# Seven block products for eight in the feed-forward of a cross-attention block

### What is the reference?

```python
x = q_x + out @ Wo.T + bo                 # attention, residual: called x2 in the kernel
h = jax.nn.silu(x @ W1.T + b1)            # W1: 2048 x 512
x = x + h @ W2.T + b2                     # W2: 512 x 2048
```

### Which lines change?

The feed-forward now handles batches in pairs: two batches side by side make a right-hand side of two column blocks, and features and weights are cut into two halves, so that each layer is a set of 2x2 by 2x2 block products. The first pair is computed plainly, with eight block products of each set (768 matmuls, as many as two batches took before). While it runs, the weights of one set after another are loaded raw, GpSimd makes four sums of weight blocks (S1 to S4), ScalarE and VectorE split all of it into high and low, and the seven left-hand factors are stored to scratch tensors in device memory.

The other three pairs use Winograd's form of Strassen's product: seven block products of 6 matmuls for each set (42 in place of 48), 672 matmuls a pair, 2,784 in the whole feed-forward. In exchange the sums of blocks have to be made. In the first layer the partial results in PSUM are copied out (z1, w, z2 by ScalarE), and added up by VectorE between TensorE's passes over the same bank. In the second layer VectorE and GpSimd make the sums of hidden blocks, ScalarE and VectorE split each of 56 right-hand factors a pair through a ring of four places, and VectorE adds the output blocks up in place (`keep`, `finish`). The left-hand factors no longer stay in SBUF: for each pair they are read back from the scratch tensors through a ring of eight slots of 0.5 MB. Residuals and outputs go through `y_buf`. The loop over batches is written out.

```diff
+ADD_AT = {"S1": (4, 0, 1, "add"), "S3": (7, 2, 0, "subtract"), "S2": (6, 4, 2, "subtract"), "S4": (5, 3, 6, "subtract")}
+FORM_AT = {"21": 0, "22": 1, "11": 2, "12": 3}
...
+LEFT = {4: 0, 1: 1, 2: 2, 5: 3, 3: 4, 6: 5, 7: 6}
+IN_A, IN_B = {2: 0, 5: 1}, {4: 0, 1: 1, 3: 2, 6: 3, 7: 4}
+DOWN = [1, 5, 6, 2, 7, 3, 4]
+UNITS = len(DOWN) * QUADS
...
+T_FROM = {1: 0, 5: 0, 6: 0, 2: 2, 7: 1, 3: 3, 4: 2}
+X_FROM = {1: (0, 0), 5: (0, 0), 6: (0, 0), 2: (0, 1), 4: (0, 1), 7: (1, 0)}
...
+    w1_scr = nc.dram_tensor("w1_scratch", [QUADS, P, 7, 512], F32).ap()
+    w2_scr = nc.dram_tensor("w2_scratch", [7, P, QUADS, 512], F32).ap()
...
+            def store_prepared(n):
+                sp.wait_ge(prep_lo, 2 * (n + 1))
+                place = w1_scr[n] if n < QUADS else w2_scr[:, :, n - QUADS, :].rearrange("j p n -> p j n")
+                if n + 2 < 2 * QUADS:
+                    load_raw(n + 2)
+                sp.dma_start(place, stage[n % 2][:, 1:8, :].bitcast(F32)).then_inc(prep_stored[n % 2], 16)
...
+            def load_c(p, c):
+                slot, _ = loads["C", p, c]
+                i, at = DOWN[c // 4], 2 * (c % 4)
+                sp.dma_start(ring[:, slot, :].bitcast(F32), w2_scr[LEFT[i], :, at:at + 2, :].rearrange("p u n -> p (u n)")).then_inc(ring_loaded[slot], 16)
...
+                for c in range(8, CHUNKS2):
+                    sp.wait_ge(t_used, UNITS * before + 2 * (c - 8) + 2)
+                    load_c(p, c)
...
+            def add(c, name):
+                to, a, b, how = ADD_AT[name]
+                return pool.tensor_tensor(comb[c][:, to, :], comb[c][:, a, :], comb[c][:, b, :], ALU.add if how == "add" else ALU.subtract)
...
+            def prepare(n):
+
+                pool.wait_ge(raw_loaded[n % 2], 32 * (n // 2 + 1))
+                add(n % 2, "S1").then_inc(prep_add, 1)
+                add(n % 2, "S3").then_inc(prep_add, 1)
+                pool.wait_ge(prep_add, 4 * n + 1)
+                add(n % 2, "S2").then_inc(prep_add, 1)
+                pool.wait_ge(prep_add, 4 * n + 3)
+                add(n % 2, "S4").then_inc(prep_add, 1)
...
+                base = UNITS * (p - 1)
+                for u in range(QUADS):
+                    pool.wait_ge(r_ready, base + 4 * QUADS + 2 * u + 1)
+                    pool.wait_ge(t2_done, QUADS * (p - 1) + u + 1)
+                    pool.tensor_tensor(h[:, u, 2, :], h[:, u, 2, :], h[:, u, 0, :], ALU.subtract).then_inc(t4_done, 1)
...
-                        pe.wait_ge(h_ready, b * FT + f + 1)
-                            mm = product(acc2[o][:, :], w2_hi[:, o * P:(o + 1) * P], w2_lo[:, o * P:(o + 1) * P],
-                                         h_hi[:, f % 2, :], h_lo[:, f % 2, :], f == 0, f == FT - 1)
...
-            def ffn(b):
-                first = is_at(b, 0)
-                for m in range(FT + 1):
-                    if m < FT and not (first and m < 3):
...
+            for u in range(QUADS):
+                if u == QUADS - 1:
+                    up_high(0, 0)
+                if u > 0:
+                    prepare_high(u + 1, 0)
+                for q in range(2 if u == 0 else 0, 4):
...
+                        for k in range(2):
+                            form, t = stage[u % 2][:, FORM_AT[f"{half + 1}{k + 1}"], :], 2 * j + k
+                            mm = product(bank[SET[j][m]][:, :], form[:, o * P:(o + 1) * P], form[:, 256 + o * P:256 + (o + 1) * P],
+                                         up_hi[t], up_lo[t], u + k == 0, u + k == QUADS)
...
+                form = stage[u % 2][:, FORM_AT[f"{r + 1}{k + 1}"], :]
+                columns = slice(kk * NQ, (kk + 1) * NQ)
+                mm = product(out[:, :], form[:, kk * P:(kk + 1) * P], form[:, 256 + kk * P:256 + (kk + 1) * P],
+                             x0_place(k, j, 0)[:, columns], x0_place(k, j, 1)[:, columns], k + kk == 0, k + kk == 2)
...
+            def left_times_right(p, u, i, out, start):
+
+                for kk in range(2):
+                    hi, lo = left1(p, u, i, 0, kk), left1(p, u, i, 1, kk)
+                    columns = slice(kk * NQ, (kk + 1) * NQ)
+                    mm = product(out[:, :], hi, lo, x_place(p, i, 0)[:, columns], x_place(p, i, 1)[:, columns],
+                                 start and kk == 0, kk == 1, not start)
+                return mm
...
+            def up_unit(p, n):
+
+                i, u = DOWN[n // QUADS], n % QUADS
+                before = p - 1
+                outs = z_bank if i in (5, 3) else w_bank if i == 2 else y_bank
+                if n % 2 == 0:
+                    wait_ring(("C", p, n // 2))
...
+                pe.wait_ge(r_ready, UNITS * before + n + 1)
+                t = n % T_RING
+                for o in range(2):
+                    mm = product(outs[o][:, :], left2(p, n, 0, o), left2(p, n, 1, o), t_hi[p % 2][:, t, :], t_lo[p % 2][:, t, :],
+                                 u == 0 and i in (1, 5, 2), u == QUADS - 1, i in (6, 7, 3, 4))
+                mm.then_inc(t_used, 1)
...
+            for p in range(1, PAIRS):
+                p5(p, 0)
+                p2(p, 0)
...
+                    left_times_right(p, u, 1, x, True).then_inc(x_mm, 1)
+                    pe.wait_ge(z1_copied, q + 1)
+                    if u == 0:
+                        pe.wait_ge(xr_ready, 7 * p)
+                    left_times_right(p, u, 3, z_bank[u % 2], False).then_inc(p3_mm, 1)
+                    pe.wait_ge(c_done, 3 * q + 1)
+                    left_times_right(p, u, 6, x, False).then_inc(x_mm, 1)
+                    if u + 1 < QUADS:
+                        p5(p, u + 1)
+                    else:
+                        up_unit(p, 0)
+                    pe.wait_ge(c_done, 3 * q + 2)
+                    left_times_right(p, u, 7, x, False).then_inc(x_mm, 1)
+                    if u + 1 < QUADS:
+                        p2(p, u + 1)
+                    else:
+                        up_unit(p, 1)
+                    pe.wait_ge(c_done, 3 * q + 3)
+                    left_times_right(p, u, 4, x, False).then_inc(x_mm, 1)
+                for n in range(2, UNITS):
+                    up_unit(p, n)
 
...
+            def prepare_high(n, half):
+
+                if half == 0:
+                    act.wait_ge(raw_loaded[n % 2], 32 * (n // 2 + 1))
+                    if n >= 2:
+                        act.wait_ge(prep_stored[n % 2], 16 * (n // 2))
+                    if n >= QUADS + 2:
+                        act.wait_ge(up_used, 2 * (n - QUADS - 1))
+                    elif n >= 2:
+                        act.wait_ge(x0_mm, 4 * (n - 1))
+                else:
+                    act.wait_ge(prep_add, 4 * (n + 1))
+                part = slice(4 * half, 4 * half + 4)
+                act.activation(stage[n % 2][:, part, 0:256], comb[n % 2][:, part, :], ACT.Copy).then_inc(prep_hi, 1)
...
+            def up_high(u, j):
+
+                if u == 0 and j == 1:
+                    act.wait_ge(x0_mm, 4 * QUADS - 1)
+                if u > 0:
+                    act.wait_ge(up_used, 2 * (u - 1) + j + 1)
+                for t in (2 * j, 2 * j + 1):
+                    act.wait_ge(h_done, 4 * u + T_QUARTERS[t] + 1)
+                    act.activation(up_hi[t], h[:, u, T_QUARTERS[t], :], ACT.Copy).then_inc(up_hi_done, 1)
...
+            def copy_z1(p, u):
+                q = QUADS * (p - 1) + u
+                act.wait_ge(p5_mm, q + 1)
+                if q > 0:
+                    act.wait_ge(c_done, 3 * q)
+                act.activation(z1_copy, z_bank[u % 2][:, :], ACT.Copy).then_inc(z1_copied, 1)
...
+            def t_high(p, n):
+
+                i, u = DOWN[n // QUADS], n % QUADS
+                before = p - 1
+                if n >= T_RING:
+                    act.wait_ge(t_used, UNITS * before + n - T_RING + 1)
+                elif n == 0:
+                    act.wait_ge(p2_mm, QUADS * p)
+                if i in (5, 6, 7, 4):
+                    ready = {5: t1_done, 6: t2_done, 7: t3_done, 4: t4_done}[i]
+                    act.wait_ge(ready, QUADS * before + u + 1)
+                else:
+                    act.wait_ge(h_done, 32 * p + 4 * u + {1: 1, 3: 3, 2: 4}[i])
+                act.activation(t_hi[p % 2][:, n % T_RING, :], h[:, u, T_FROM[i], :], ACT.Copy).then_inc(t_hi_done, 1)
...
+            for p in range(1, PAIRS):
+                copy_z1(p, 0)
+                copy_w(p, 0)
...
+                    silu(u, 0, h[:, u, 0, :])
+                    act.wait_ge(p3_mm, q + 1)
+                    if q > 0:
+                        act.wait_ge(c_done, 3 * q - 1)
+                    act.activation(z2_copy, z_bank[u % 2][:, :], ACT.Copy).then_inc(z2_copied, 1)
...
+            def prepare_low(n, half):
+
+                dve.wait_ge(prep_hi, 2 * n + half + 1)
+                part = slice(4 * half, 4 * half + 4)
+                dve.tensor_tensor(stage[n % 2][:, part, 256:512], comb[n % 2][:, part, :], stage[n % 2][:, part, 0:256].bitcast(F32),
```

(234 more changed lines are left out.)

506 lines of the change are left out of this document (381 added, 125 removed).

### Where does the old version spend its time?

The page is one execution under the profiler, slowest core; times in us unless marked ns, Lnnn a source line. Parts: engine busy times, 40 slices in busy tenths (PEclk is TensorE's granted clock), DMA queues, the critical chain, the costliest instruction groups (busy, mean ns, idle before and its releaser), DMA issues.

```text
span 1127.5 us, 16231 instructions
## 1 busy us (share of the span) xinstructions
PE 1107.1 (98%) x5516; PEld 897.2 (80%) x5516; DVE 537.1 (48%) x1016; ACT 412.9 (37%) x1414; POOL 203.1 (18%) x201
## 2 busy tenths in 40 slices
PE   7899999999999999999999999999999999999998
PEld 6677777777777777888888888888888888888887
DVE  5886877877878674434124114124114224114222
ACT  3268887887878882321111111111111111111110
POOL 5525445455455330000000000000000000000000
PEclk8999999999999999999999999999999999999999
DMA  7433233232331433233003003002002001101000
GB/s 219 161 136 107 72 120 103 88 120 63 118 129 54 148 113 112 94 131 113 1 1 112 0 0 112 0 0 110 1 0 79 32 0 74 37 0 48 27 0 37
DMA packets 49541, 80.98 MB, mean 72 GB/s; under 512 B 21035, under 2 KB 21035, under 8 KB 47467
## 3 DMA queue, kind: packets, MB, share of 16 engines
q1 hardware_dynamic: 49515, 80.65, 21.4%
HBM read 49.57 MB, written 22.68 MB: 64 GB/s over the span
## 4 chain that ended last, share of the span: by engine, by line
PE 89%; DVE 6%; ACT 3%; issue 1%; DMA 1%; POOL 0%; SPq 0%; DVEq 0%; ACTq 0%; POOLq 0%
PE bank L416 26%; PE bank L418 25%; PE bank L417 25%; PE bank L543 5%; PE bank L563 4%; PE bank L581 2%; ACT probs L758 2%; PE bank L427 2%; DVE x_tok L803 2%; DVE probs_t L803 1%; DVE neg_max L908 1%; ACT q_pair L709 1%; DMA probs_t<-in_ctx 1%; DVE q_pair L824 0%; DVE stats L791 0%
## 5 line engine op out<-in xcount | busy, mean ns | idle before, releaser
L728 ACT ACTIVATE h_f<-bank,vec 128x512 f32<-128x512 f32 x128 | 88.2, 690 | 581.7 <-PE bank L418 581.7
L886 DVE CAST h_hi<-h_f 128x512 fp32r<-128x512 f32 x128 | 54.6, 426 | 473.3 <-ACT h_f L728 471.2
L758 ACT ACTIVATE probs<-bank,neg_max 128x120 f32<-128x120 f32 x512 | 178.3, 364 | 63.1 <-DVE neg_max L908 61.2
L416 PE MATMUL bank<-x_hi,w_hi 128*128 128x512 f32 x512 | 199.7, 390 | 0.0
L418 PE MATMUL bank<-x_lo,w_hi 128*128 128x512 f32 x512 | 199.2, 389 | 0.0
L417 PE MATMUL bank<-x_hi,w_lo 128*128 128x512 f32 x512 | 199.2, 389 | 0.0
L416 PE MATMUL bank<-h_hi,w_hi 128*128 128x512 f32 x512 | 199.2, 389 | 0.0
L417 PE MATMUL bank<-h_hi,w_lo 128*128 128x512 f32 x512 | 199.2, 389 | 0.0
L418 PE MATMUL bank<-h_lo,w_hi 128*128 128x512 f32 x512 | 199.2, 389 | 0.0
L397 POOL TENSOR_TENSOR probs<-probs,row_inv 128x480 f32<-128x480 f32 x128 | 127.2, 994 | 200.1 <-DVE row_inv L893 199.9
L908 DVE TENSOR_REDUCE neg_max<-bank 128x4 f32<-128x480 f32 x128 | 83.6, 653 | 62.9 <-PE bank L543 60.9
(11 more groups left out here) (100 smaller groups left out, 1307.1 us busy)
## 6 DMA issues: line engine op xcount, KB each, us to landing
x_tok<-in_x SPq DMA_DIRECT2D x8, 1024.0 KB, 5.4
xT_now<-in_xT SPq DMA_DIRECT2D x8, 1024.0 KB, 4.9
x_scratch<-x_out SPq DMA_DIRECT2D x32, 256.0 KB, 2.1
x_in<-x_scratch SPq DMA_DIRECT2D x8, 1024.0 KB, 5.2
w_raw<-in_w SPq DMA_DIRECT2D x32, 256.0 KB, 2.9
x_res<-x_in SPq DMA_DIRECT2D x8, 1024.0 KB, 4.5
out_y<-w_raw SPq DMA_DIRECT2D x32, 256.0 KB, 2.1
k_pair<-k_scratch SPq DMA_DIRECT2D x128, 60.0 KB, 2.0
```

What stands on the lines that cost most here:

```text
L416: pe.matmul(out, hi, moving_hi, start=start, stop=False)
L728: act.activation(h_f[:, m % 2, :], hidden_bank(b, m)[:, :], ACT.Silu, bias=vec[:, V_B1 + m:V_B1 + m + 1]).then_inc(silu_done, 1)
L758: e = act.activation(probs[:, g % 2, t, h * NK:(h + 1) * NK], s_bank[s % 2][:, h * NK:(h + 1) * NK], ACT.Exp, bias=neg_max[:, g % 2, c:c + ...
L886: dve.tensor_copy(h_hi[:, m % 2, :], h_f[:, m % 2, :]).then_inc(hhi_done, 1)
```

### How long did it take before?

| what | value |
|---|---|
| time, median of 3 runs | 1129.94 us (1128.89 to 1133.47) |
| the profiled execution's own time | 1129.48 us |
| its span in the profile | 1127.5 us |
| mean granted TensorE clock | 0.995 of full speed |
| TensorE matmul (PE) busy | 1107.1 us, 98% of the span |
| VectorE (DVE) busy | 537.1 us, 48% |
| ScalarE (ACT) busy | 412.9 us, 37% |
| GpSimd (POOL) busy | 203.1 us, 18% |
| moved by DMA | 80.98 MB, mean 72 GB/s |
| chain that ended last | PE 89%, DVE 6%, ACT 3% |

### Did it help?

The edit saved 4.5% of the run time.

| kernel | time, median | ratio to the kernel before (95% interval) | span |
|---|---|---|---|
| before | 1130.56 us | | 1127.5 us |
| changed | 1079.31 us (1078.28 to 1080.57) | 0.9545 (0.9521 to 0.9568) | 1078.0 us |

The change makes the kernel 51 us faster, 5 us less than was forecast; 49.5 us of it show in the two profiled spans. The windows of the changed kernel answer to the earlier trace rows; the columns are the same.

The account below looks back on a forecast made before the run. The prediction took TensorE, busy without a gap, to bound the feed-forward: 1130 us less 65 for the removed matmuls, plus about 9 for stalls, start and end, gives 1074 us, range 1065 to 1092.

Parts of the forecast that it names:

- 288 matmuls fewer: Feed-forward, three pairs: 96 fewer matmuls in each, at 0.2265 us, take 65.2 us off the path that sets the end.
- stalls inside the three pairs: Feed-forward, three pairs: added work that does not quite fit beside TensorE costs 2 to 3 us on each pair.
- after the last matmul: End of the kernel: the last output block is stored in one piece, costing 1 us.
- the start: Start of the new feed-forward: the first weights wait for GpSimd's sums, costing 1 us.
- 2 x 0.69 = 1.38 us: Second layer, first sixteen units: VectorE's split and sum, plus gaps, against TensorE's 1.36 us; the ring of four absorbs most.
- The strongest counter-case: Weight reloads in the pairs: at only 200 GB/s a pair takes 181 us; kernel near 1160 us; chance of slower 0.07.
- DMA's limit near 305 GB/s: Weight reloads in the pairs: about 305 GB/s available against 240 GB/s needed, so loading stays hidden behind the eight slots.

### Why was the prediction right in direction and 5 us too low?

**Main cause: 288 matmuls fewer on an engine that hardly ever waits.** The kernel is faster because each of three pairs of batches issues 96 matmuls fewer, and in that stretch TensorE is the only thing that sets the pace: 288 x 0.2265 us = 65.2 us. With the eighth product issued again and all else kept, the time went from 1079.3 to 1143.1 us, 63.8 us up (one execution), and TensorE issued 2,250 matmuls in 510 us, the rate of the kernel before (2,252). The span shows 49.5 us of these 65.2; the rest was given back elsewhere:

| where | predicted | measured in the spans |
|---|---|---|
| 288 matmuls removed | -65.2 us | -65.2 us |
| stalls inside the three pairs | 6 to 9 us | 0.7 us |
| last attention batch, ahead of the feed-forward | 1 us | 11.1 us (39.1 to 50.2 us) |
| after the last matmul | 1 us | 1.3 us (3.4 to 4.7 us) |
| ahead of the last batch, in code that the change leaves alone | 0 | 1.9 us |
| left over | | 0.7 us |

That the time came out only 5 us off is in part luck: two terms were wrong in opposite directions, the stalls by 5 to 8 us too much and the start by 10 us too little.

**The sums, splits and copies fit, better than forecast.** The forecast gave 2 to 3 us of stalls to each pair, because it added up two recorded lengths of VectorE, 2 x 0.69 = 1.38 us, for each unit of six matmuls in the second layer, which takes TensorE 1.36 us. That step was wrong: the records overlap, as those of matmuls do. VectorE's splits and sums, one after the other without a wait, start 0.60 us apart (start, length, engine, line):

```profile
699.38 0.69 DVE L1467 TENSOR_TENSOR h<-h 128x512 f32<-128x512 f32 x1
699.98 0.68 DVE L1458 TENSOR_TENSOR region<-h,region 128x512 fp32r<-128x512 f32 x1
700.59 0.68 DVE L1467 TENSOR_TENSOR h<-h 128x512 f32<-128x512 f32 x1
701.19 0.68 DVE L1458 TENSOR_TENSOR region<-h,region 128x512 fp32r<-128x512 f32 x1
```

So a split and a sum take 1.20 us, less than TensorE's 1.36, and VectorE gains on TensorE where the forecast had it fall behind: the split that ended at 697.06 us was taken up at 697.64, the next one, ended at 698.26, at 699.00. In the 20 us in which VectorE looks fullest (19.92 us busy, 34 operations) TensorE is busy for all 20 us (90 matmuls):

```profile
700.00:720.00 20.00, 20.00 (x90) 16.57 (x89) 19.92 (x34) 9.27 (x15) 0.00 (x0) 1.00 1.00 384
```

The only wait of TensorE in the three pairs is one of 0.7 us, at 632.0 us, for a load of first-layer weights that was issued at 618.1 us and took 13.8 us to land.

**The step that failed was the start: 1 us was given to it, and it took 11.** The forecast looked for the danger at GpSimd's sums of the first weights. They were done in time: TensorE waits for none of them. What it left out is that the last attention batch now has to split the x2 of both batches of the first pair on VectorE (before, of one batch), between operations that attention waits for, and from a load that is issued late. TensorE's waits in this batch, 4.8, 1.8 and 0.3 us, and at most 3.4 us by the clock make up 10.3 of the 11.1 us. Two things bring them about:

- *The load.* Its issue stands in one queue behind the load of V (the attention values), which waits for products of the batch before. It went out at 393.75 us; VectorE, which works in order, came to it at 396.0 us and stood for 4.70 us, and with it the maximum, the exponentials and the scores: 4.79 us without work for TensorE. With the load issued ahead of V's the batch shrank from 50.2 to 45.3 us and the kernel took 1073.4 us, 5.9 us less.
- *The place of the splits.* With the load early, 6.2 of the 11.1 us were still there: more than 2 us of splitting in each of slots 6 and 7 (the batch has 16 steps, slots 0 to 15) made the inverse of the row sums late, GpSimd's normalisation after it, and TensorE waited 1.51 us for that. With the load left late and the splits moved to slots 9, 10, 13 and 14 the batch took 40.6 us, and the kernel 1070.5 us, 8.8 us less, though TensorE then stood 2.48 us at slot 15 for the second batch's split.

Part of either loss is the clock. Over the 20 us from 400 us on, in which the 4.79 us wait lies, the granted clock of TensorE is 0.83, where it was 1.00 before (0.50, from 404.7 to 411.6 us, right behind the wait); that is at most 0.17 x 20 us = 3.4 us of full-speed work. With the load early, the mean over 374 to 415 us is 0.96; with the splits moved it stays at 1.00. The Trainium skill describes this pattern (page "TensorE: Matmul & The Clock Gate", section "HAM oscillation — how this bites in real kernels"): a wait for data lets the clock drop, and the matmuls behind the wait run slow. The trace agrees: the first four score matmuls after the 4.79 us take 1.21 us, against about 0.7 for four at the full clock. Not every wait does it: behind the 2.48 us at slot 15 the clock stayed at 1.00. The two remedies were not tried together, so what they would give at once is open.

**The strongest counter-case, reloads limited by DMA to 200 GB/s, was far off.** In that case a pair would have taken 181 us in place of 152. The forecast itself put DMA's limit near 305 GB/s, by dividing the 186 GB/s of the first 60 us by a busy share of 0.61. With the second layer's loads doubled, DMA moved 386 to 419 GB/s at a share of 1.02 to 1.03, and the kernel grew by only 23 us. The start of the kernel was a poor place to read the ceiling: 37% of the DMA packets there are smaller than 512 bytes, in the busiest 20 us of the changed kernel 10% (that this is the reason was not tested). The Trainium skill's page "DMA: Bandwidth & Descriptors", section "Where 436 GB/s comes from", gives 435 GB/s for the fabric and about 358 GB/s, half of what a memory stack gives two cores, for transfers between HBM and SBUF. The measured 419 GB/s, part of it copies within device memory, stays under the first; the changed kernel itself moves 384 GB/s over 20 us, above the second, so here, with one core at work, the measurement decides against 358 as its limit.

**The 1.9 us ahead of the last batch** lie in code that the change does not touch. The first score matmul of that batch starts at 374.4 us in the kernel before, at 376.3 in the changed one, and at 377.3, 373.9, 374.6 and 378.1 us in the four variants, which have the same code up to there. The granted clock of the first 60 us differs between them (0.91 before, 0.89 changed, and 0.91 in the two variants that start at 373.9 and 374.6 us, 0.86 in the other two). So this looks like scatter of the start, as far as one trace of each kernel can show it.

### What carries over to other kernels?

Where one engine is busy without a gap, work taken from it is worth its full time, and the sums that replace it are free as long as each fits behind one piece of that engine's work. Whether they fit is read from the distance between starts, not from recorded lengths, which can overlap. Look for the price at the seam instead: in the stage that must prepare the new one, count what each in-order engine and each in-order load queue gets inserted between operations that the old stage waits for, and read from the timeline whether the data can be there when the engine comes to them. A wait of a few us on a full TensorE can cost more than its length, since the clock may fall with it, as it did here behind 4.79 us and not behind 2.48 us.

### What did the runs show of the hardware?

VectorE and GpSimd take longer for some operations when both run. In the changed kernel the same 128x1024 subtraction takes 1.23 us while GpSimd is idle and 1.89 us when GpSimd multiplies at the same time, and GpSimd's 128x480 multiply takes 1.34 us beside VectorE's copy and subtraction, and 0.99 us elsewhere, also beside VectorE's maximum (at 406.00 us); the same pairs of lengths return at the other two splits of the batch. VectorE, then GpSimd:

```profile
403.25 0.67 DVE L1338 CAST region<-x_raw 128x1024 fp32r<-128x1024 f32 x1
403.94 1.89 DVE L1340 TENSOR_TENSOR region<-x_raw,region 128x1024 fp32r<-128x1024 f32 x1
```

```profile
403.41 1.34 POOL L591 TENSOR_TENSOR probs<-probs,row_inv 128x480 f32<-128x480 f32 x1 [6.89 <-DVE row_inv L1352]
406.00 0.99 POOL L591 TENSOR_TENSOR probs<-probs,row_inv 128x480 f32<-128x480 f32 x1 [1.25 <-DVE row_inv L1352]
```

The Trainium skill's "GPSIMD Engine Reference", section "Key points", names a shared access to SBUF as the reason for such contention, with VectorE operations of two SBUF inputs among those that it concerns; the lengths agree with it, and no run here isolated it.
